# A GRU's TensorE loop: a body of eight steps against one of four with a branch inside

**Profiler page.** One profiled execution on the slowest core, in us unless ns is written; L12 is line 12 of the kernel. 1 busy time (PEld: TensorE's weight loads), 2 busy tenths in 40 slices (PEclk: granted clock), 3 DMA queues, 4 the chain that ended last, 5 costly groups with the idle time before them and its releaser, 6 DMA issues.

```text
span 3020.7 us, 204121 instructions
## 1 busy us (share of the span) xinstructions
PE 2366.5 (78%) x88656; PEld 2163.5 (72%) x88656; DVE 1587.3 (53%) x9106; ACT 1223.6 (41%) x5986; POOL 885.0 (29%) x1830
## 2 busy tenths in 40 slices
PE   8877877778787787877778777787777877778787
PEld 7766767667776776767767777676776767767677
DVE  6554545455454554545545555454554555545456
ACT  3433434344343443434334443343433434434343
POOL 3323223232232322323223232232322323223231
PEclk9999999999999999999999999999999999999999
DMA  3000000000000000000000000000000000000000
GB/s 122 19 24 18 24 22 20 22 19 23 22 19 24 18 24 19 22 23 20 23 17 24 22 20 23 17 24 22 20 23 17 24 22 20 24 17 23 22 22 20
DMA packets 85079, 71.40 MB, mean 24 GB/s; under 512 B 9490, under 2 KB 75410, under 8 KB 83474
## 3 DMA queue, kind: packets, MB, share of 16 engines
q1 hardware_dynamic: 84240, 57.81, 6.5%
q10 hardware_dynamic: 4, 0.02, 0.0%
HBM read 41.01 MB, written 16.78 MB: 19 GB/s over the span
## 4 chain that ended last, share of the span: by engine, by line
PE 77%; issue 21%; DVE 1%; DMA 1%; ACT 0%; SPq 0%; DVEq 0%
PE u_bank L613 35%; PE v_bank L613 16%; PE y_bank L548 7%; PE d_bank L520 5%; PE b_bank L520 5%; PE a_bank L520 5%; PE c_bank L520 3%; DMA wh<-in_w_hh 1%; DVE w_sub L1026 0%; PE u_bank L536 0%; PE v_bank L541 0%; DVE scanned L1073 0%; DVE pre_t L971 0%; DVE wq_sums L1011 0%; ACT scan_on L959 0%
## 5 line engine op out<-in xcount | busy, mean ns | idle before, releaser
L613 PE MATMUL u_bank<-wh,scanned 128*16 128x128 f32 (+1 forms) x16384 | 679.5, 286 | 451.1 <-issue 443.5
L971 DVE STREAM_TRANSPOSE pre_t<-u_bank 128x32 f32<-128x32 f32 (+1 forms) x3072 | 455.9, 199 | 939.1 <-PE u_bank L613 913.4
L613 PEld LDWEIGHTS u_bank<-wh,scanned 128*16 128x16 f32 (+1 forms) x16384 | 473.0, 106 | 527.7 <-issue 510.1
L613 PE MATMUL v_bank<-wh,scanned 128*16 128x128 f32 (+1 forms) x16384 | 684.4, 290 | 47.6 <-issue 45.5
L613 PE MATMUL u_bank<-wh,reset_state 128*16 128x128 f32 (+1 forms) x16384 | 656.5, 283 | 47.2 <-issue 43.6
L613 PEld LDWEIGHTS v_bank<-wh,scanned 128*16 128x16 f32 (+1 forms) x16384 | 539.6, 110 | 95.6 <-issue 76.0
L314 POOL TENSOR_TENSOR x_parts<-z_of 128x96 f32<-128x96 f32 x744 | 339.5, 456 | 704.4 <-DVE h_sums L991 307.1
L613 PEld LDWEIGHTS u_bank<-wh,reset_state 128*16 128x16 f32 (+1 forms) x16384 | 485.6, 107 | 81.7 <-issue 66.8
L936 ACT ACTIVATE r_gate<-pre_t 128x16 f32<-128x16 f32 (+1 forms) x1536 | 234.5, 215 | 716.0 <-DVE pre_t L971 712.1
L314 POOL TENSOR_TENSOR z_of<-z_of 128x96 f32<-128x96 f32 x558 | 255.0, 457 | 800.2 <-DVE reset_state L1124 648.4
L959 ACT ACTIVATE scan_on<-pre_t 128x16 f32<-128x16 f32 (+1 forms) x1536 | 237.5, 218 | 466.9 <-DVE pre_t L971 466.9
(11 more groups left out here) (129 smaller groups left out, 3250.6 us busy)
## 6 DMA issues: line engine op xcount, KB each, us to landing
y_io<-in_x_res SPq DMA_DIRECT2D x256, 64.0 KB, 2.4
out<-y_io SPq DMA_DIRECT2D x256, 64.0 KB, 1.8
x_all<-in_x_t SPq DMA_DIRECT2D x62, 256.0 KB, 2.8
w_all<-in_w_x SPq DMA_DIRECT2D x2, 1536.0 KB, 7.7
wh<-in_w_hr SPq DMA_DIRECT2D x1, 1024.0 KB, 12.1
wh<-in_w_hz SPq DMA_DIRECT2D x1, 1024.0 KB, 14.0
wh<-in_w_hh SPq DMA_DIRECT2D x1, 1024.0 KB, 16.0
wq<-in_w_q SPq DMA_DIRECT2D x1, 1024.0 KB, 6.2
```

What stands on the lines that cost most here:

```text
L613: mm = nc.tensor.matmul(gate_rows(g, par, slice(Q * j, Q * j + rows)), of, wh[g][:, m, P * j:P * (j + 1)], start=False, stop=(m == G - 1), ...
L971: nc.vector.transpose(flat(pre_t[g][:, a:b]), gate_part(g, par, a, b)).then_inc(done, 1)
```

**Timings so far.**

| what | before |
|---|---|
| time, median of 3 | 3023.98 us (3018.06 to 3029.14) |
| profiled execution, its own time | 3022.58 us |
| its span | 3020.7 us |
| granted TensorE clock, mean | 0.934 |
| TensorE matmul, busy | 2366.5 us (78%), 88656 records |
| VectorE, busy | 1587.3 us (53%) |
| ScalarE, busy | 1223.6 us (41%) |
| chain that ended last | PE 77%, issue 21%, DVE 1%, DMA 1% |
| DMA engines, first slice and the others | 3 tenths, then 0 |

**Computes.**

```python
def gru_residual(x, h0, ...):          # x: 16 sequences, 512 positions, 512 channels
    Xz, Xr, Xh = x @ Wxz.T + bxz, x @ Wxr.T + bxr, x @ Wxh.T + bxh
    for t in range(512):
        Z = sigmoid(Xz[t] + H @ Whz.T + bhz)
        R = sigmoid(Xr[t] + H @ Whr.T + bhr)
        H = Z * H + (1 - Z) * tanh(Xh[t] + (R * H) @ Whh.T + bhh)
        Y[t] = H @ Whq.T + bhq
    return x + Y
```

**Patch.** Only TensorE's program has a new loop. Its body is now four steps, half a turn. It stands in two nested loops: an outer one over 63 turns, an inner one of two passes. In each of the four gaps a branch on the inner counter picks the x products of the first or of the second half; a second branch inside leaves them out in the last turn. The loop's first instruction is put at slot 0 of a fetch block, and each of the two loops has a prefetch hint for its closing branch at the head of every pass. The half turns before and after the loop are written out.

The plain x products of the first eight pairs are made in the first half turn and ahead of it: two go straight to the gates' banks, the other six to the banks that x's blocks use later, from which ScalarE copies them to SBUF (x_first) and later to the gates' banks. The second group of x rows is loaded earlier, and so is the second turn's x. VectorE's and GpSimd's programs are not changed. ScalarE's keeps its loop over whole turns. Here is the core of the diff, TensorE's part and then ScalarE's:

```diff
+            def plain_to_gates(q):
+                par = q % 2
+                plain(q, lambda rows, lo, hi: u_bank[par][rows, lo:hi], 0, RH)
+                plain(q, lambda rows, lo, hi: v_bank[rows, P * par + lo - RH:P * par + hi - RH], RH, P)
+
+            def plain_to(q, to):
+                plain(q, lambda rows, lo, hi: to[rows, lo:hi], 0, COLS).then_inc(plain_done, 1)
...
+            def half_turn(i, t, x_gap, first=False, end=False):
+                for c in range(4):
                     par, s = divmod(c, 2)
-                    end = last and odd == 1
-                    q = t // 2 if static else None
-                    if s == 0 and (not static or q >= 2):
-                        pe.wait_ge(u_put[par], i)
-                    recur(R, t, c)
-                    if first and s8 == 0:
-                        plain(1, 0, range(G))
-                    if s == 0 and (not static or q >= 2):
+                    if s == 0 and not (first and par == 0):
+                        if first:
+                            pass
+                        else:
+                            pe.wait_ge(u_put[par], i)
+                    recur(R, t + c, c)
+                    if first and c == 0:
+                        plain_to(2, a_bank)
+                    if s == 0 and not first:
                         pe.wait_ge(v_put[par], i)
-                    if s == 0 and static and 1 <= q < 7:
-                        pe.wait_ge(v_put[1 - par], (q + 1) // 2)
-                    recur(Z, t, c)
+                    recur(Z, t + c, c)
+                    if first and c == 0:
+                        plain_to(3, b_bank)
...
-                    recur(H, t, c)
...
-                    if s8 == 0 and ends:
...
+                    recur(H, t + c, c)
+                    x_gap(c)
...
+            def plain_gap(c):
+
+                if c == 0:
+                    pe.wait_ge(x_rest_loaded, 16)
+                elif c >= 2:
+                    pe.wait_ge(bank_ready, c - 1)
+                plain_to(4 + c, (c_bank, d_bank, a_bank, b_bank)[c])
+
+            def batch_begins(c, n):
+
+                if c == 0:
+                    pe.wait_ge(a_started, n + 1)
+                    pe.wait_ge(x_loaded, 16 * (n + 1))
+                    pe.wait_ge(w_sub_made, 3)
+                    x_products(a_bank, 1, FIRST).then_inc(p1a_done, 1)
+                elif c == 1:
+                    pe.wait_ge(b_put_a, n + 1)
+                    pe.wait_ge(s_ready[2], n + 1)
+                    pe.wait_ge(w_sub_made, 9)
+                    x_products(a_bank, 6, FIRST).then_inc(p6a_done, 1)
+                    x_products(b_bank, 2, FIRST).then_inc(p2a_done, 1)
+                elif c == 2:
+                    pe.wait_ge(c_put_a, n + 1)
+                    pe.wait_ge(s_ready[3], n + 1)
+                    pe.wait_ge(s_ready[4], n + 1)
+                    pe.wait_ge(w_sub_made, 15)
+                    x_products(a_bank, 7, FIRST).then_inc(p7a_done, 1)
+                    x_products(c_bank, 3, FIRST, (0, 1))
+                else:
+                    x_products(c_bank, 3, FIRST, (2,)).then_inc(p3a_done, 1)
+                    pe.wait_ge(b_started_a, n + 1)
+                    pe.wait_ge(w_sub_made, 18)
+                    x_products(b_bank, 5, FIRST).then_inc(p5a_done, 1)
+                    pe.wait_ge(d_started, n + 1)
+                    pe.wait_ge(x_sub_made, 4 * n + 4)
+                    pe.wait_ge(w_sub3_made, 1)
+                    x_products(d_bank, 1, SECOND).then_inc(p1d_done, 1)
+
+            def batch_goes_on(c, n):
+
+                if c == 0:
+                    pe.wait_ge(z22a_out, n + 1)
+                    x_products(a_bank, 4, FIRST).then_inc(p4a_done, 1)
+                    pe.wait_ge(b_put_d, n + 1)
+                    pe.wait_ge(w_sub3_made, 5)
+                    x_products(d_bank, 6, SECOND).then_inc(p6d_done, 1)
+                elif c == 1:
+                    x_products(b_bank, 2, SECOND).then_inc(p2d_done, 1)
+                    pe.wait_ge(c_put_d, n + 1)
+                    x_products(d_bank, 7, SECOND, (0,))
+                elif c == 2:
+                    x_products(d_bank, 7, SECOND, (1, 2, 3)).then_inc(p7d_done, 1)
+                    x_products(c_bank, 3, SECOND, (0,))
+                else:
+                    x_products(c_bank, 3, SECOND, (1, 2, 3)).then_inc(p3d_done, 1)
+                    pe.wait_ge(b_started_d, n + 1)
+                    pe.wait_ge(w_sub3_made, 6)
+                    x_products(b_bank, 5, SECOND).then_inc(p5d_done, 1)
+
+            def batch_ends(n):
+
+                pe.wait_ge(z22d_out, n)
+                pe.wait_ge(w_sub3_made, 7)
+                x_products(d_bank, 4, SECOND).then_inc(p4d_done, 1)
+
+            def batch_gap(c, n, later):
+                with pe.If(later):
+                    with pe.If_lt(pe.to_reg(n), turns - 2):
+                        batch_goes_on(c, n)
+                with pe.Else():
+                    if c == 0:
+                        with pe.If(n):
+                            batch_ends(n)
+                    with pe.If_lt(pe.to_reg(n), turns - 2):
+                        batch_begins(c, n)
+
...
-            keep_busy(4)
             pe.wait_ge(x_first_loaded, 16)
-            for cols in range(2):
-                pe.wait_ge(wx_loaded[cols], 16)
-                plain(0, cols, range(G))
+            pe.wait_ge(wx_loaded[0], 16)
+            pe.wait_ge(wx_loaded[1], 16)
+            plain_to_gates(0)
+            plain_to_gates(1)
+            pe.wait_ge(x_second_loaded, 16)
+            pe.wait_ge(bias_ready, 1)
             pe.wait_ge(sums_zeroed, 2)
-            turn_loop(pe, turn)
+            half_turn(0, 0, plain_gap, first=True)
+            with nc.Fori(0, turns - 1, engines=[mybir.EngineType.PE], head_slot={mybir.EngineType.PE: 0}, hint_back_edge=True) as n:
+                with nc.Fori(0, 2, engines=[mybir.EngineType.PE], hint_back_edge=True) as later:
+                    half_turn(2 * n + 1 + later, 8 * n + 4 + 4 * later, lambda c: batch_gap(c, n, later))
+            half_turn(2 * turns - 1, 8 * turns - 4, lambda c: None, end=True)
             project_y(1).then_inc(y_projected, 1)
 
...
+            def keep_plain(q):
+                act.wait_ge(plain_done, q - 1)
+                of = (c_bank, d_bank, a_bank, b_bank)[q % 4]
+                nc.scalar.copy(x_first[:, q - 2], of[:, 0:COLS]).then_inc(plain_out, 1)
 
...
-                    if s == 0 and (not static or n >= 2):
+                    if s == 0 and (not first or p >= 2):
                         put_v(par, x_part(p, n))
-                    if s == 0 and static and 1 <= 4 * n + p < 7:
-                        if 4 * n + p > 0:
-                            act.wait_ge(plain_done, 4 * n + p)
-                        put_u(1 - par, bias_rows)
-                        put_v(1 - par, bias_rows)
+                    if first:
+                        for q in {0: (2, 3), 1: (4,), 2: (5,), 3: (6,), 4: (7,)}.get(s8, ()):
+                            keep_plain(q)
                     if s8 == 0 and ends:
                         p5_out_first(n - 1)
...
```

More of the change, by code:

```diff
@@ L69, in gru @@
         x_parts = sb("x_parts", [P, 4, COLS])
+        x_first = sb("x_first", [P, 6, COLS])
         wq_sums = sb("wq_sums", [P, 4, half, G * YW])
@@ L120, in gru @@
         x_first_loaded = sem("x_first_loaded")
+        x_second_loaded = sem("x_second_loaded")
         x_rest_loaded = sem("x_rest_loaded")
@@ L137, in gru @@
         plain_done = sem("plain_done")
+        plain_out = sem("plain_out")
+        bank_ready = sem("bank_ready")
         u_put = [sem("u_put0"), sem("u_put1")]
@@ L243, in _ @@
             sp.dma_start(w_all[:, 6:8], w_x[:, 2:4]).then_inc(wx_loaded[1], 16)
+            sp.dma_start(x_plain[:, 0, 2:4], x_t[0][:, 2:4]).then_inc(x_second_loaded, 16)
             for g in range(3):
                 sp.dma_start(wh[g][:], w_h[g]).then_inc(wh_loaded[g], 16)
-            sp.dma_start(x_plain[:, 0, 2:4], x_t[0][:, 2:4]).then_inc(x_rest_loaded, 16)
+            sp.dma_start(x_plain[:, 1], x_t[1]).then_inc(x_rest_loaded, 16)
             load_x(0)
@@ L253, in _ @@
             load_res(1, 1)
-            sp.wait_ge(x_rest_loaded, 16)
-            sp.dma_start(x_plain[:, 1], x_t[1]).then_inc(x_rest_loaded, 16)
             turn_loop(sp, turn)
@@ L522, in x_products, with plain @@
                 return mm
-            def plain(q, cols, ms):
+            def plain(q, to, cols, width):
                 n, p = divmod(q, 4)
                 row, i = divmod(p, 2)
-                par = q % 2
-                for m in ms:
+                for m in range(G):
                     k, j = divmod(m, 2)
                     x = x_plain[:, n, X_RAW[row, k]].rearrange("p (i j q) -> p i j q", i=2, j=2)[:, i, j]
-                    w = w_all[:, 4 + W_RAW[k, cols]].rearrange("p (j t c) -> p j t c", j=2, t=G)[:, j]
```

(47 more changed lines are left out.)

**After the run.** Run time went down by 25.7%.

The changed kernel took 2252.35 us, the median of 10 executions, against 3017.87 us for the kernel before on the same chips: a ratio of 0.743 (95% interval 0.7396 to 0.7464). The profiled execution took 2232.46 us, with a span of 2230.7 us. Three of the ten executions of the changed kernel took 2280 to 2341 us at a slightly lower granted clock (0.985 to 0.993), and the ratio leaves those out.

The account below looks back on a forecast made before the run. TensorE was taken to bound the kernel. With code kept, a turn is 37.6 us of work plus 2.5 of waits and 2 of branches, 42.1; 63 turns are 2652 us, plus about 60: forecast 2700 us, range 2580 to 3250.

Parts of the forecast that it names:

- That the body stays in the instruction memory: TensorE's loop: the new body, some 1800 instructions or a little over seven pieces, is kept between passes and no longer fetched.
- the rival: TensorE's loop: nothing is kept, both passes fetch eight pieces, 49 to 60 us a turn, about 3400 us; chance a good third.
- TensorE's own work: One turn of TensorE's loop: 1384 matmul records at 0.87 us for 32, 37.6 us.
- Waits for other engines and branches: One turn of TensorE's loop: an estimated 2.5 us of waits for VectorE and ScalarE, plus 2 us for the new branches.
- The rest outside the loop: Outside the 63 turns: loading, the first half turn and the last add about 60 us.
- The hints: TensorE's closing branch, with stops of 3.64 and 2.43 us before: the rival's fetch cost stands even when the hint hides the branch.
- The moved first products: The first x products, moved outside the loop: worth a few us at most.

**Why the time fell by a quarter, and why the forecast of 2700 us was too high.**

**The main cause, shown.** The body of TensorE's loop now fits in the eight fetch blocks of 256 instructions that the engine keeps, so the loop runs without fetching code: 21 fetches in the whole execution against 822 before, none between 100 and 2200 us. A turn of eight steps fell from 47.4 to 34.0 us, of which 9.4 us is idle time and 4.0 us busy time, with the granted clock of the turn up from 0.93 to 1.00. Code that is never executed, put into the same loop, showed the bound: with 1968 slots, in eight blocks, 21 fetches and 2315 us; with 2160 slots, in nine, 1148 fetches and 4435 us, one execution each. The nine fetches are not a matter of size alone: the unchanged body, laid so that it reaches into a ninth block, took 597 fetches and 3308 us.

**That the body stays in the instruction memory.** This was the forecast, and its mechanism was right. The Trainium skill, "Advanced Engine Details and Errata", section ISA Cache, gives 128 KB for TensorE and 256 instructions to 16 KB; an estimate from these figures is that 2048 slots would stay, and the runs agree (1968 kept, 2160 not). The same section's "Only 2 cache lines!" does not hold for TensorE on this chip: bodies that lie in eight blocks of 256 slots were kept.

**That the fetcher holds one block ahead, so perhaps nothing is kept.** This was the rival, at about 3400 us. Its observation was right and its conclusion was not: TensorE stops at most new blocks in every kernel here whose body is not kept, and still 21 fetches were enough for the changed one. How far ahead code is fetched and how much stays behind are two different numbers. Its price was a little low: with nine blocks a pass the kernel took 4435 us, 69 us for the 18 fetches of a turn if 76 us are taken off for the rest. That is 3.8 us a fetch, where the rival had 3.04 to 3.75; sixteen would make an estimated 61 us a turn, where it had 49 to 60.

**The step that failed: TensorE's own work, 37.6 us a turn, was 32.0.** The mechanism was right and this term of the sum was mis-sized; it alone is most of the way to a time below the whole range of 2580 to 3250 us. The forecast took 0.87 us for 32 matmul records for all 1384 records of a turn, 37.6 us. Only the 768 records of the gates take that, with 128 columns. The chain shows 0.22 us for 16 records of the output (64 columns) and 0.49 us for 24 of x (96 columns). A turn is then 20.9 us for the gates, 224 x 0.0138 = 3.1 us for the output and 392 x 0.0204 = 8.0 us for x, 32.0 us. The 5.6 us between are 353 us over 63 turns. The shorter pieces stood in the chain of the kernel before as well:

```profile
1500.22 0.49 PE d_bank L520 x24
...
1509.03 0.22 PE y_bank L548 x16
```

So did a warning: in a turn of the kernel before TensorE was busy for 36.95 us at a granted clock of 0.93, less than the 37.6 us that the forecast took for a turn without stops.

**Waits for other engines and branches, forecast at 4.5 us a turn.** A turn of the whole loop took 34.2 us on average (2129 us for 86148 records), so with 32.0 us of work 2.2 us are left for this term, which is 145 us less over 63 turns. The two stops at the closing branches of the nested loops are 1.2 us of it (0.23 and 0.94). TensorE hardly ever waits for VectorE now: 13 waits, 9.0 us in the whole execution. The rest outside the loop was forecast at 60 us and came to 76 us (2231 less 63 x 34.2). The forecast's terms add up to 2712 us before rounding to 2700, and with these three put right they give 2712 - 353 - 145 + 16 = 2230 us, the span of 2231 us. The last two terms are differences to the measured time, so that the sum closes proves nothing more; the 32.0 us come from the pieces themselves.

**The hints.** The forecast gave them only the stops at the closing branch. Their worth in this kernel is another: without them it took 3156 us, 1.068 times the kernel before, with nine fetches a turn. The account that fits is that once a turn the block behind the body is fetched, and with eight blocks already held it costs all eight; with the body cut to seven blocks the kernel without hints took 2210 us and 20 fetches. The Trainium skill, "Runtime: NRT & Kernel Launch", section Instruction fetch mechanics, calls the memory a FIFO with sequential prefetch. The nine fetches of such a turn agree with that. The section also says that a taken branch whose target lies outside a window of two pages forces a fetch of the target; that does not hold here: the inner loop's closing branch went back over the whole body without a hint, and the second pass fetched nothing. On the kernel before, whose body has eleven blocks' worth of code, a hint alone gave 0.961 of the time (2856 us).

**The moved first products** were forecast at a few us. No run changed them alone, but the traces bound them. VectorE's scans, four to a step, show how far the recurrence is. Those of the fifth step begin at 60.6 us against 43.4 us in the kernel before, so the start became 17 us longer. Those of the seventeenth begin at 119.9 us against 117.9 us. None of the 790 us is won before that; all of it comes from the loop behind it.

**What to carry to other kernels.**

Where TensorE idles with no releaser, count the instruction fetches in a turn of its loop, and the slots of the body (four for a float32 product). A body of up to eight blocks of 256 slots, laid from a block's first slot, with a hint where all eight are used, ran without fetches here; a branch between two arms, at an estimated 0.2 us, is a cheap way to get there. Beyond the bound nothing degrades slowly: 192 slots too many took this loop from 2315 to 4435 us, so keep some distance: the body that lay in seven blocks ran without fetches and without a hint.

For an estimate, price each kind of matmul by its own row, since 64, 96 and 128 columns took 14, 20 and 27 ns a record here.

**What the runs showed of the hardware that was not expected.**

- One block over the limit is not one fetch more but all of them. A ninth block led to 9 fetches a turn where it came in once, and to 18 where it came in twice.
- By the counts, the block behind a loop's last is fetched although the loop branches back: 13 fetches a turn in the kernel before, about 12 with a hint, and 9 for a body of eight blocks without hints. In the last case two fetches start together at the turn's end, and none at the end of the inner pass; why only there was not found.
- Being short of code also lowers the clock. The mean granted clock was 0.998 with the code kept, 0.924 without hints and 0.87 with nine blocks. In the kernel without hints TensorE stood 5.58 us; in the stretch behind it (1509.54 to 1513.15 us) the granted clock was 0.50, the lower level of 1.2 GHz, and 32 records took 1.91 and 1.71 us in place of 0.87 us:

```profile
1509.54:1513.15 3.61, 3.61 (x74) 2.97 (x77) 0.88 (x6) 0.76 (x4) 0.39 (x1) 0.50 0.02 5
```
